# A decay attention stage: fp32r products of high and low bits, and a mask fetched as shifted rows of one series

### What is the reference?

```python
def _decay_mask(L, gamma, dtype):          # L = 112, one block of W = 128
    i = jnp.arange(L)
    diff = i[:, None] - i[None, :]
    safe_exp = jnp.maximum(diff, 0).astype(dtype)
    in_block = jnp.where(diff >= 0, gamma ** safe_exp, jnp.zeros((), dtype))
    ...

def _L0_attn_ref(x, Wqkv, bqkv, Wproj, bproj, gamma):   # x: 16 x 112 x 256, Wqkv: 256 x 768
    qkv = x @ Wqkv + bqkv
    q, k, v = jnp.split(qkv, 3, axis=-1)
    attn = jnp.einsum('bqd,bkd->bqk', q, k) / math.sqrt(d)
    attn = attn * mask[None, :, :]
    attn = jax.nn.softmax(attn, axis=-1)
    out = jnp.einsum('bqk,bkd->bqd', attn, v)
    return out @ Wproj + bproj

x = _layernorm(x + _L0_attn_ref(x, ...))
```

### What was edited?

The first two weight matrices of the attention (queries and keys, values) and x are split into fp32r high bits (a cast on ScalarE) and the rest (a subtract on VectorE). Each projection product, until now one f32 matmul, is three fp32r matmuls: high by high, high by low, low by high. The low bits of the next chunk of x are taken ahead of that chunk's projection.

The mask's powers are computed by GpSimd as one column of 112 in the load stage, behind a column of zeros. Both are stored to DRAM as one series, and fetched back with a source pattern whose rows overlap (row p starts at element p + 1). TensorE multiplies that tile by a flipped identity, which gives the mask. In the load stage, `gamma` is now fetched first, and SyncE waits for the powers between the second and the third chunk of x.

```diff
-def stage_load(nc, x_in, x, xt, ident, pairs, gate):
+def stage_load(nc, x_in, x, xt, ident, pairs, gate, gamma, gamma_in, powers, hankel, flip):
         @block.sync
         def _(sp):
+            sp.dma_start(gamma[:], gamma_in).then_inc(gamma_loaded, 16)
             for c in range(NC):
                 part = slice(c * CB, (c + 1) * CB)
                 sp.dma_start(x[:, part, :], x_in[part].rearrange("b t d -> t b d")).then_inc(loaded[c], 16)
+                if c == 1:
+                    sp.wait_ge(powers_ready, 1)
+                    sp.dma_start(series[0:T].rearrange("(p a) -> p a", a=1), powers[:, 0:1]).then_inc(series_stored, 16)
+                    sp.dma_start(series[T:2 * T].rearrange("(p a) -> p a", a=1), powers[:, 1:2]).then_inc(series_stored, 16)
             for tile, source in pairs:
                 sp.dma_start(tile, source).then_inc(pairs_loaded, 16)
-            if pairs:
-                sp.wait_ge(pairs_loaded, 16 * len(pairs))
+            sp.wait_ge(series_stored, 32)
+            hankel_of = bass.AP(tensor=series.tensor, offset=series.offset + 1, ap=[[1, T], [1, T]])
+            sp.dma_start(hankel[:], hankel_of).then_inc(pairs_loaded, 16)
+            sp.wait_ge(pairs_loaded, 16 * len(pairs) + 16)
 
         @block.gpsimd
         def _(pool):
+            pool.iota(row[:], pattern=[[0, 1]], base=0, channel_multiplier=1,
+                      allow_small_or_imprecise_dtypes=True).then_inc(row_ready, 1)
+            pool.memset(powers[:, 0:1], 0.0)
+            pool.wait_ge(row_ready, 1)
+            pool.wait_ge(gamma_loaded, 16)
+            pool.tensor_tensor(powers[:, 1:2], gamma[:], row[:], ALU.pow).then_inc(powers_ready, 1)
             pool.memset(ident[:], 0.0).then_inc(ident_zero, 1)
             pool.wait_ge(ident_zero, 1)
...
+            pool.memset(flip[:], 0.0).then_inc(flip_one, 1)
+            pool.wait_ge(flip_one, 1)
+            pool.affine_select(out=flip[:], in_=flip[:], compare_op=ALU.not_equal, fill=1.0, base=1 - T,
+                               pattern=[[1, T]], channel_multiplier=1)
             pool.memset(gate[:], 0.0)
...
-def stage_decay_attention(nc, x, xt, ident, w, wp, qk_bias, v_bias, y_bias, gam, ahead):
+def stage_decay_attention(nc, x, xt, ident, w, wp, qk_bias, v_bias, y_bias, hankel, flip, ahead):
...
-        power = s.sb("power", [T, T])
         mask = s.sb("mask", [T, T])
         half = s.sb("half", [T, CB])
-        xs = s.sb("xs", [P, DC, CT])
+        xs = [s.sb(f"xs_{part}", [P, DC, CT], F32R) for part in ("high", "low")]
+        ws = [s.sb(f"w_{part}", [P, DC, 3 * D], F32R) for part in ("high", "low")]
...
         @block.gpsimd
         def _(pool):
-            c = Chain(pool, pool_chain)
             pool.memset(half[:], -0.5).then_inc(half_ready, 1)
-
-            c.link(pool.iota(power[:], pattern=[[-1, T]], base=0, channel_multiplier=1,
-                             allow_small_or_imprecise_dtypes=True))
-            c.link(pool.tensor_scalar_max(power[:], power[:], 0.0))
-            c.link(pool.tensor_tensor(mask[:], gam[:].broadcast_to([T, T]), power[:], ALU.pow))
-            pool.affine_select(out=mask[:], in_=mask[:], compare_op=ALU.is_ge, fill=0.0, base=0,
-                               pattern=[[-1, T]], channel_multiplier=1).then_inc(mask_ready, 1)
             with pool.Fori(0, NC) as c:
                 pool.wait_ge(var_ready, c + 1)
                 pool.tensor_tensor(rstd[:], var[:], half[:], ALU.pow).then_inc(rstd_ready, 1)
...
             def project_queries_keys(c):
-                pe.wait_ge(xs_ready, c + 1)
+                if isinstance(c, int) and c == 0:
+                    pe.wait_ge(w_low, 1)
+                pe.wait_ge(xs_low, c + 1)
                 for m in range(4):
                     if m == 2:
                         wait(pe, y_added, c - 1)
                     for k in range(DC):
-                        last = nc.tensor.matmul(ps[:, m, 0:CT], w[:, k, m * P:(m + 1) * P], xs[:, k, :],
-                                                start=k == 0, stop=k == DC - 1)
+                        last = split_product(nc, ps[:, m, 0:CT], [a[:, k, m * P:(m + 1) * P] for a in ws],
+                                             [a[:, k, :] for a in xs], k == 0, k == DC - 1)
                     last.then_inc(qk_done, 1)
 
             def project_values(c):
+                if isinstance(c, int) and c == 0:
+                    pe.wait_ge(w_low, 2)
                 if isinstance(c, int) and c == 1:
                     pe.wait_ge(chain, CB)
                 for j in range(CB):
                     for k in range(DC):
-                        last = nc.tensor.matmul(ps[0:T, 4 + j // 2, (j % 2) * D:(j % 2 + 1) * D],
-                                                xs[:, k, j * T:(j + 1) * T], w[:, k, 2 * D:3 * D],
-                                                start=k == 0, stop=k == DC - 1)
+                        last = split_product(nc, ps[0:T, 4 + j // 2, (j % 2) * D:(j % 2 + 1) * D],
+                                             [a[:, k, j * T:(j + 1) * T] for a in xs],
+                                             [a[:, k, 2 * D:3 * D] for a in ws], k == 0, k == DC - 1)
                 last.then_inc(v_done, 1)
...
+            nc.tensor.matmul(ps[0:T, 7, 0:T], hankel[:], flip[:], start=True, stop=True).then_inc(mask_done, 1)
             project_queries_keys(0)
             project_values(0)
...
             def step(c, first, last_chunk):
                 if not last_chunk:
                     wait_apart(act, act_passed, (v_done, c + 1))
-                    nc.scalar.copy(xs[:], xt[:, :, ds((c + 1) * CT, CT)]).then_inc(xs_ready, 1)
+                    nc.scalar.copy(xs[0][:], xt[:, :, ds((c + 1) * CT, CT)]).then_inc(xs_ready, 1)
...
-            nc.scalar.copy(xs[:], xt[:, :, 0:CT]).then_inc(xs_ready, 1)
+            for i, part in enumerate(W_PARTS):
+                nc.scalar.copy(ws[0][:, :, part], w[:, :, part]).then_inc(w_high, 1)
+                if i == 0:
+                    nc.scalar.copy(xs[0][:], xt[:, :, 0:CT]).then_inc(xs_ready, 1)
             queries_keys(0)
             over_chunks(act, step)
...
+            def low_bits(c):
+                dve.wait_ge(xs_ready, c + 1)
+                nc.vector.tensor_sub(xs[1][:], xt[:, :, ds(c * CT, CT)], xs[0][:].bitcast(F32)).then_inc(xs_low, 1)
+
             def step(c, first, last_chunk):
 
+                if not last_chunk and not first:
+                    low_bits(c + 1)
...
+            dve.wait_ge(mask_done, 1)
+            nc.vector.tensor_copy(mask[:], ps[0:T, 7, 0:T]).then_inc(mask_ready, 1)
+            for i, part in enumerate(W_PARTS):
+                dve.wait_ge(w_high, i + 1)
+                nc.vector.tensor_sub(ws[1][:, :, part], w[:, :, part], ws[0][:, :, part].bitcast(F32)).then_inc(w_low, 1)
+                if i == 0:
+                    low_bits(0)
             values(0, Chain(dve, chain))
+            low_bits(1)
             dve.wait_ge(mask_ready, 1)
             dve.wait_ge(half_ready, 1)
             over_chunks(dve, step)
...
-                pairs = [(gamma[:], rows(i["L0_attn_gamma"], T)),
-                         (w[:], i["L0_attn_Wqkv"].rearrange("(c p) n -> p c n", p=P)),
+                powers, hankel, flip = f.sb("powers", [T, 2]), f.sb("hankel", [T, T]), f.sb("flip", [T, T])
+                pairs = [(w[:], i["L0_attn_Wqkv"].rearrange("(c p) n -> p c n", p=P)),
                          (wp[:], i["L0_attn_Wproj"].rearrange("(c p) n -> p c n", p=P)),
                          (v_bias[:], rows(bqkv[2 * D:3 * D], T)), (y_bias[:], rows(i["L0_attn_bproj"], T))]
                 pairs += [(qk_bias[:, m:m + 1], column(bqkv, m)) for m in range(2 * DC)]
-                stage_load(nc, i["x"], x, xt, ident, pairs, gw)
-                stage_decay_attention(nc, x, xt, ident, w, wp, qk_bias, v_bias, y_bias, gamma, ahead)
+                stage_load(nc, i["x"], x, xt, ident, pairs, gw, gamma, rows(i["L0_attn_gamma"], T), powers, hankel, flip)
+                stage_decay_attention(nc, x, xt, ident, w, wp, qk_bias, v_bias, y_bias, hankel, flip, ahead)
```

More of the change, by code:

```diff
@@ L117, in column @@
     return ap[m * P:(m + 1) * P].rearrange("(p a) -> p a", a=1)
-def stage_load(nc, x_in, x, xt, ident, pairs, gate):
+def stage_load(nc, x_in, x, xt, ident, pairs, gate, gamma, gamma_in, powers, hankel, flip):
     with Stage(nc, "load") as s:
         ps = s.banks("ps", 4)
+        row = s.sb("row", [T, 1])
+        series = s.dram("series", [2 * T])
+        gamma_loaded, row_ready, powers_ready = s.sem("gamma_loaded"), s.sem("row_ready"), s.sem("powers_ready")
+        series_stored, flip_one = s.sem("series_stored"), s.sem("flip_one")
         loaded = [s.sem(f"loaded{c}") for c in range(NC)]
@@ L198, in stage_decay_attention @@
         act_passed, dve_passed = s.sem("act_passed"), s.sem("dve_passed")
-        mask_ready, pool_chain = s.sem("mask_ready"), s.sem("pool_chain")
```

(3 more changed lines are left out.)

### What did one profiled run look like?

The page is one execution under the profiler, slowest core; times in us unless marked ns, Lnnn a source line. Parts: engine busy times, 40 slices in busy tenths (PEclk is TensorE's granted clock), DMA queues, the critical chain, the costliest instruction groups (busy, mean ns, idle before and its releaser), DMA issues. The chain is left out here.

```text
span 2350.0 us, 47641 instructions
## 1 busy us (share of the span) xinstructions
PE 2131.9 (91%) x15487; PEld 1816.6 (77%) x15487; DVE 1666.7 (71%) x4138; ACT 1269.8 (54%) x2640; POOL 530.5 (23%) x455
## 2 busy tenths in 40 slices
PE   8789999977999997998699999789999999999996
PEld 5578788756999975665588787678888888888885
DVE  2467778775888865666477777677777767677667
ACT  3256666753677744666466667444444444444443
POOL 3200000033111052323100000013333333333333
PEclk9889999998999998999799999899999999999999
DMA  4066676422766631000466665233444444343443
GB/s 120 4 146 132 122 141 132 101 69 72 232 216 216 202 90 36 0 0 1 117 137 132 130 136 139 56 94 95 121 107 108 99 111 122 89 123 84 104 87 95
DMA packets 235961, 253.82 MB, mean 108 GB/s; under 512 B 61073, under 2 KB 227298, under 8 KB 235810
## 3 DMA queue, kind: packets, MB, share of 16 engines
q1 hardware_dynamic: 232258, 242.73, 41.9%
q0 software_dynamic: 3552, 9.18, 1.3%
HBM read 202.95 MB, written 41.55 MB: 104 GB/s over the span
## 5 line engine op out<-in xcount | busy, mean ns | idle before, releaser
L846 ACT ACTIVATE cross_pr<-cross_sc,cross_mn 112x375 f32<-112x375 f32 x512 | 307.8, 607 | 222.5 <-DVE cross_mn L942 219.9
L2514 POOL TENSOR_TENSOR switch_gl<-switch_gb,switch_gh 128x896 fp32r<-128x896 f32 (+1 forms) x124 | 259.0, 2089 | 545.1 <-ACT switch_gh L2710 545.1
L942 DVE CUSTOM_DVE_ANT_0 cross_sc<-cross_ps,cross_masked 112x375 f32<-112x375 f32 x512 | 271.6, 543 | 83.1 <-PE cross_ps L731 80.3
L739 PE MATMUL cross_ps<-all_ident,cross_pr 112*125 112x112 f32 x1536 | 255.3, 275 | 42.5 <-DVE cross_pt L949 41.7
L739 PEld LDWEIGHTS cross_ps<-all_ident,cross_pr 112*125 112x125 f32 x1536 | 232.6, 189 | 67.2 <-DVE cross_pt L949 38.5
L2778 DVE SCALAR_TENSOR_TENSOR switch_vt<-switch_ps,switch_chosen,switch_vt 128x128 f32<-128x128 f32 x448 | 126.2, 344 | 202.0 <-PE switch_ps L107 196.7
L731 PE MATMUL cross_ps<-cross_k,cross_q 96*112 96x376 f32 x512 | 212.9, 417 | 13.8 <-DMA cross_k<-cross_k_dram 11.1
L105 PE MATMUL switch_ps<-switch_gh,switch_ow 128*128 128x448 f32 x512 | 193.2, 377 | 18.7 <-POOL switch_gl L2514 14.7
L106 PE MATMUL switch_ps<-switch_gl,switch_ow 128*128 128x448 f32 x512 | 188.5, 368 | 0.0
L107 PE MATMUL switch_ps<-switch_gh,switch_ow 128*128 128x448 f32 x512 | 188.0, 367 | 0.0
L105 PE MATMUL switch_ps<-switch_vw,switchgates_xh 128*128 128x512 f32 x448 | 184.9, 413 | 2.5 <-ACT switch_vt L2689 2.5
(11 more groups left out here) (415 smaller groups left out, 5552.6 us busy)
## 6 DMA issues: line engine op xcount, KB each, us to landing
switch_gb<-switch_gt_rows SPq DMA_DIRECT2D x124, 448.0 KB, 4.8
experts_w_raw<-in_L_ffn_w_dram SPq DMA_DIRECT2D x42, 1024.0 KB, 5.4
cross_k<-cross_k_dram SPq DMA_DIRECT2D x96, 375.0 KB, 8.2
cross_k_dram<-cross_ks SPq DMA_DIRECT2D x32, 750.0 KB, 4.5
all_place<-in_ctx_dram SPq DMA_DIRECT2D x32, 375.0 KB
cross_q<-cross_q_dram SPq DMA_DIRECT2D x192, 56.0 KB, 4.4
all_place<-in_L_ffn_v_w_dram SPq DMA_DIRECT2D x16, 512.0 KB, 6.4
all_place<-in_L_ffn_o_w_dram SPq DMA_DIRECT2D x8, 1024.0 KB, 7.8
```

What stands on the lines that cost most here:

```text
L739: last = nc.tensor.transpose(ps[0:KP, TURNED + h % 2, t * T:(t + 1) * T], pr[:, h % NB, t * KP:(t + 1) * KP], ident[0:T, 0:T])
L846: nc.scalar.activation(pr[:, h % NB, :], sc[:, h % NB, :], ACT.Exp, bias=mn[parity][:, h:h + 1], scale=-1.0).then_inc(exped, 1)
L942: nc.vector.tensor_tensor_reduce(out=sc[:, h % NB, :], in0=ps[0:T, SCORES + h % 2, 0:S2], in1=mask_of[:], scale=-0.25, scalar=3e38, op0=AL ...
L2514: pool.tensor_tensor(gl[u % 2][:, experts, :], gb[buffer_of(u)][:, experts, :], gh[u % 2][:, experts, :].bitcast(F32), ALU.subtract).then_ ...
```

### How fast was the old version?

| what | value |
|---|---|
| time, median of 3 (lowest to highest) | 2355.05 us (2353.12 to 2357.45) |
| profiled execution: its own time / its span | 2351.92 us / 2350.0 us |
| TensorE busy over the span | 91% |
| first instruction of the decay stage / of the stage after it | 15.10 us / 113.47 us |
| granted clock of TensorE, 15.0 to 28.3 us / 28.3 to 86 us | 0.78 / 1.00 |
| VectorE subtract, 128 x 896 f32 (another stage), mean | 1.09 us |
| ScalarE copy of one chunk into `decay_xs`, 128 x 896 f32 | 0.94 us |
| fp32r product of 128 x 448 / of 128 x 256 (later stages), mean of one record | 0.37 us / 0.30 us |
| GpSimd power, 112 x 112 / 112 x 4 | 18.2 us / 1.01 us |
| one DMA issue of SyncE, 0 to 8 us | about 0.5 us |
| load stage: rate of the DMA engines, 4 to 12 us | some 300 GB/s, engines over 90% busy |

### Faster or slower?

The edit hardly moved the run time (+0.22%).

The changed kernel takes 2359.51 us (median of 11 runs, 2357.35 to 2362.85), the kernel before 2355.05 us: a ratio of 1.0022, with a 95% interval from 1.0013 to 1.0032. It is slower by some 4.5 to 5 us.

| stretch | before | after | difference |
|---|---|---|---|
| load stage (start to SyncE's first issue of the decay stage) | 15.10 us | 23.40 us | +8.30 us |
| decay stage (to SyncE's first issue of the next stage) | 98.37 us | 96.91 us | -1.46 us |
| all that follows | 2236.53 us | 2236.39 us | -0.14 us |

A forecast was written before the change was run, and what follows sets the result against it. It took TensorE to set the pace in the first 113 us. Load stage 1.5, start 1.1, chunk 1 0, chunks 2 and 3 -1.4 sum to +1.2 us: 2356.2 us, range 2351.5 to 2360.

The forecast's parts named there:

- The load stage: Before the decay stage: `gamma` goes first, SyncE holds the second half of x for the powers, two stores: some 1.5 us longer.
- The way in which it might be slower: Load stage: `gamma` still takes 7.1 us to land, x and weights starve, stage ends 5 us later, about 2360.5 us.
- TensorE sets the pace, busy almost without a gap: First 113 us: TensorE is the bound in the decay stage; other engines end its waits by little.
- The mask's wait is worth nearly nothing: Decay stage: VectorE waits 4.77 us for the mask, but the probabilities are turned right behind the next projections on TensorE.
- The start of the decay stage: A cast and two subtracts ahead of TensorE cost 2.5 us, of which chunk 0's shorter products return 1.4: +1.1 us.
- The second chunk (chunk 1): Decay stage: gains 1.2 us, but its low bits come about 1.3 us after TensorE wants them: nothing left.
- The two chunks behind it: Chunks 2 and 3 of the decay stage: shorter split query, key and value products gain 0.7 us each.
- the first half of the query and key gain: Middle chunks: of products going from 6.0 to 4.9 us, this part is lost as TensorE waits over 0.21 us for drained banks.

### Why was the prediction wrong?

The prediction was 2356.2 us and no measurable change. The time, 2359.51 us, lies within its range of 2351.5 to 2360, but the kernel is slower, clear of its interval. The main cause: the two stores that write the powers to DRAM, 112 neighbouring elements of 4 bytes each, one from each partition. Behind them the DMA rate fell from about 300 to 55 GB/s for some 7 us. The second half of x and the weights, issued after them, came late; SyncE took 8.56 us instead of 2.04 to issue the four bias columns, and the fetch of the mask's rows, for which it waits last, went out only at 16.67. So the load stage ended at 23.40 instead of 15.10 us. With two stores of as many bytes, each one row of 448 bytes, the fetch went out at 9.65, the stage ended at 16.26 us and the kernel took 2352.28 us, not measurably different from before (0.9991 [0.9981, 1.0001]); with the same four-byte pieces 64 bytes apart the stage ended at 16.22 us and the kernel took 2353.51 us. That the time lies within the range is luck: the load stage took 6.8 us more than its term, the decay stage gave back 1.2 us more than its terms, and the medians differ by only 4.5 us where the profiled executions differ by 6.7.

- **The load stage, forecast as "some 1.5 us".** This is the step that failed: it measured 8.3 us. The forecast counted what SyncE does, the fetch of `gamma` in front, the wait and two more issues. That part was well sized: with the stores written as rows, everything but their form cost 1.2 us. It put at nothing, without a reason, what 0.9 KB written in neighbouring pieces of 4 bytes do to the transfers around them; that was 7.1 us.
- **The way in which it might be slower.** The forecast named a late `gamma`, which would starve x, and 2360.5 us. The time nearly came out, the mechanism did not, and that too is luck: `gamma` was used 2.8 us after its issue, and with SyncE's wait for the powers taken away the stage still ended at 21.99 us.
- **TensorE sets the pace, busy almost without a gap.** This holds for the decay stage only up to 86 us. From there to 113 us, in the kernel before, TensorE was busy 14.86 of 27 us. No projection is left there, so the sum is not touched.
- **The mask's wait is worth nearly nothing.** This held. VectorE no longer waits for the mask, and the first exponential did not come any sooner after the projections: ScalarE has it behind the next chunk's four query and key stores in its program. With only the split in place and the mask still from GpSimd's 18.2 us power, VectorE waited 2.7 us for it, the exponential also started right behind the fourth store, and the round from the first chunk's scores to the second's took 18.51 us, against 18.60 in the changed kernel, whose mask is there early.
- **The start of the decay stage, forecast as +1.1 us, for a cast and two subtracts now stand ahead of TensorE.** TensorE's first projection began 3.47 us into the stage instead of 1.01, as forecast, 2.5 us later. The first scores came 0.44 us later than before (13.40 against 12.96 us into the stage), so more was given back than thought. By how much is uncertain: over six traces with this same decay stage the first scores came 12.59 to 13.54 us into it.
- **The second chunk (chunk 1), forecast to gain nothing, for TensorE would wait for its low bits.** This held: from scores to scores 18.60 against 18.43 us, with TensorE waiting 1.45 us for the low bits.
- **The two chunks behind it, forecast to gain 0.7 us each.** The direction held, the size was low: 1.28 and 1.23 us. The split records of 256 columns followed each other at 0.12 us, not the 0.14 estimated, and 24 of them take 2.8 instead of 3.4 us. That the first half of the query and key gain would not be collected was right: TensorE's wait for the banks that VectorE drains grew from 0.21 to 0.72 us.
- **In sum** the decay stage was forecast to gain 0.3 us and gained 1.46 (one trace of each; six traces with this decay stage took 95.61 to 97.09 us, the one before 98.37). With the split alone it gained 0.96 us, and the kernel took 2354.07 us (0.9992 [0.9982, 1.0002]), a gain too small to be measured in the time.

The Trainium skill's page "DMA: Bandwidth & Descriptors", section "Specifications", gives 512 bytes as the least transfer for full rate and says that smaller ones are done by read-modify-write. By that rule alone four-byte writes should be slow wherever they land, and rows of 448 bytes lie below its limit too. The runs agree only in part: neighbouring ones took 6.3 and 9.6 us to land, and as many of the same size 64 bytes apart took 3.1 and 3.8 us and cost the stage nothing that can be seen beside the two rows (16.22 against 16.26 us). The measurement decides here.

What stays open: why neighbours do this. Whether it takes several DMA engines writing into the same few bytes at once, or whether one engine would be as slow, was not tried. That doubling the stores, with the second pair into another series, cost only 2.2 us more in the load stage would fit two places that are fought over side by side, but this is only argued.

### What carries over to other kernels?

A column of partitions stored to packed DRAM addresses is a transfer of one element per piece (224 elements left in 256 packets, and the load stage grew by 8.3 us): turn it into a row first (16.26 us; what the turning costs was not measured, as the rows held a constant), or space its elements out (16.22 us), and keep it away from loads that something waits for. Size a store by its pieces and where they land, not by its bytes, by the cost of its issue or by the time to its landing alone. And before removing a wait, read what stands next in the program of the engine that consumes the result: here the exponential stood behind four other instructions, so VectorE's wait of 4.77 us for the mask could go and change nothing.

### What did the runs show of the hardware that was not expected?

- Two stores of 112 neighbouring 4-byte elements took 6.3 and 9.6 us to land, and the DMA rate fell from about 300 to 55 GB/s for some 7 us; 64 bytes apart they took 3.1 and 3.8 us and the rate stayed.
- The pieces themselves were short, and the fall came behind them: issued from ScalarE's queue, their 256 packets took 0.6% of the engines' time in 32 us. In the changed kernel 274 packets under 512 B passed from 5 to 8 us, and from 8 to 16 us, at 59 GB/s, only 22.
- Issuing them from ScalarE's own queue left them as slow (10.7 and 12.5 us to land), and the total DMA rate fell to about 30 GB/s for a while as well, although nothing of SyncE's stood behind the stores in that queue.
- Twice as many of these writes, the second half to another series, cost 2.2 us more in the load stage, not 7. The first half then landed in 3.0 and 5.5 us, while the rate fell to about 30 GB/s for 9 us.
